# Half-height key and value products in pairs, and shared layer norms in two attention prologues

## What was changed

In a2 the weights of keys and values are loaded twice, into rows 0 to 63 and 64 to 127. The turned context holds two sequences one above the other, instead of being spread over four in 64 rows. Values of two sequences, and keys of two sequence pairs, are then products on the upper and the lower 64 rows, issued one after the other and into two banks. In both attentions the norms of group 0 are scaled by VectorE while POOL does those of group 1, with buffers of statistics for two groups; queries and keys for the first scores are made ahead of the other products of group 0, and a bank is taken in the order of use.

```diff
-        yT = sb("yT", [cy, BG * keys]) if not self_attn else zT
+        yT = sb("yT", [P, BG // 2 * keys]) if halves else zT
...
+            def take(pe, what, g, i=0):
+                if len(taken) >= NB:
+                    signal, count = emptied(*taken[-NB])
+                    pe.wait_ge(signal, count)
+                bank_of[what, g, i] = ring[len(taken) % NB]
+                taken.append((what, g, i))
+                return bank_of[what, g, i]
...
             # make_v
-                nc.tensor.matmul(bank[0:keys, :], yT[:, bcols(b, keys)], aw.wv[:, :],
-                                 start=True, stop=True).then_inc(v_mm, 1)
+                elif b % 2 == 0:
+                    for half in range(2):
+                        bank = take(pe, "v", g, b + half)
+                        rows = slice(half * cy, (half + 1) * cy)
+                        nc.tensor.matmul(bank[0:keys, :], yT[rows, bcols(b // 2, keys)], aw.wv[rows, :],
+                                         start=True, stop=True).then_inc(v_mm, 1)
...
             # make_k
-                nc.tensor.matmul(bank[:, 0:BG * keys], aw.wk[:, bcols(c)], yT[:, :],
-                                 start=True, stop=True).then_inc(k_mm, 1)
+                elif c % 2 == 1:
+                    banks = [take(pe, "k", g, c - 1 + half) for half in range(2)]
+                    for i in range(2):
+                        for half in range(2):
+                            rows = slice(half * cy, (half + 1) * cy)
+                            product = nc.tensor.matmul(banks[half][:, bcols(i, 2 * keys)],
+                                                       aw.wk[rows, bcols(c - 1 + i)], yT[rows, :],
+                                                       start=True, stop=True)
+                            if i == 1:
+                                product.then_inc(k_mm, 1)
...
             # ScalarE, take_k
+                elif c % 2 == 1:
+                    for half in range(2):
+                        act.wait_ge(k_mm, g * HC + c + half)
+                        bank = bank_of["k", g, c - 1 + half]
+                        for i in range(2):
+                            cc = c - 1 + i
+                            dst = k[g % 2][:, cc, :].rearrange("p (b o t) -> p b o t", o=2, t=keys)[:, :, half, :]
+                            src = bank[:, bcols(i, 2 * keys)].rearrange("p (b t) -> p b t", t=keys)
+                            last = nc.scalar.activation(dst, src, ACT.Identity, bias=aw.bk[:, cc:cc + 1])
+                        last.then_inc(k_done, 1)
...
             # VectorE, prologue
-            for g in range(2):
-                first_stats(g, g)
-                first_aggr(g)
-                first_var(g)
-                second_stats(g, g)
-                second_aggr(g)
-                second_var(g)
-                if g == 0:
-                    for b in range(BG):
-                        take_v(0, b, 0, ring[2])
+            first_stats(0)
+            first_aggr(0)
+            if self_attn:
+                first_stats(1)
+                first_aggr(1)
+                dve.wait_ge(rstd_done, 1)
+                normed(z, lambda b: xin[0][:, b, :], mv[0], rstd[0], P, xhat_done)
+                ...  # times ln1_g, plus ln1_b, into x1
+                second_stats(0)
+                second_aggr(0)
+                dve.wait_ge(rstd2_done, 1)
+                normed(z, lambda b: x1[:, b, :], mv2[0], rstd2[0], P, z_done)
+            else:
+                second_stats(0)
+                second_aggr(0)
+                dve.wait_ge(rstd_done, 1)
+                normed(z, lambda b: w.xr[:, batch_cols(0, b)], mv[0], rstd[0], P, z_done)
+                dve.wait_ge(rstd2_done, 1)
+                normed(yn, lambda b: yin[0][:, b, :], mv2[0], rstd2[0], keys, y_done)
+                ...  # statistics of group 1
...
             # POOL, prologue of a1
-            for g in range(2):
-                first_norm(g, g)
-                if self_attn:
-                    affine(g)
-                residuals(g)
-                second_norm(g, g)
+                first_power(1)
+                first_norm(1)
+                second_power(0)
+                residuals(0)
+                affine(1)
+                second_power(1)
+                second_norm(1)
+                residuals(1)
```

More of the change, by code:

```diff
@@ L212, in attention @@
     aw = w.attn[name]
[L214 to L221, removed]
+    SB = 4
+    NB = 8 - SB
+    halves = not self_attn
     with ExitStack() as ctx:
@@ L246, in attention @@
         yn = sb("yn", [keys, BG, cy]) if not self_attn else None
[L247 to L254, removed]
+        st = [sb(f"st{i}", [P, BG, 6]) for i in range(2)]
+        mv = [sb(f"mv{i}", [P, BG, 2]) for i in range(2)]
+        veps = [sb(f"veps{i}", [P, BG]) for i in range(2)]
+        rstd = [sb(f"rstd{i}", [P, BG]) for i in range(2)]
+        st2 = [sb(f"st2{i}", [P, BG, 6]) for i in range(2)]
+        mv2 = [sb(f"mv2{i}", [P, BG, 2]) for i in range(2)]
+        veps2 = [sb(f"veps2{i}", [P, BG]) for i in range(2)]
+        rstd2 = [sb(f"rstd2{i}", [P, BG]) for i in range(2)]
         z = sb("z", [P, BG, C])
         zT = sb("zT", [C, TOK])
-        yT = sb("yT", [cy, BG * keys]) if not self_attn else zT
+        yT = sb("yT", [P, BG // 2 * keys]) if halves else zT
         q = [sb(f"q{i}", [P, HC, TOK]) for i in range(2)]
@@ L268, in attention @@
         oT = [sb(f"oT{i}", [P, HC, TOK]) for i in range(2)]
-        ps_s = [ps(f"ps_s{j}") for j in range(HPC)]
+        ps_s = [ps(f"ps_s{i}") for i in range(SB)]
         ring = [ps(f"ring{i}") for i in range(NB)]
@@ L335, in wait_for_bank, with score_bank @@
[L335 to L351, removed]
+        def score_bank(n, j):
+            return ps_s[(n * HPC + j) % SB]
@@ L380, in _, with turn_z @@
         def _(pe):
-            def turn_z(g, bank):
+            def turn_z(g):
                 pe.wait_ge(z_done, g + 1)
+                bank = take(pe, "z", g)
                 for b in range(BG):
@@ L387, in turn_z, with turn_y @@
                 last.then_inc(z_mm, 1)
-            def turn_y(g, bank):
+            def turn_y(g):
                 pe.wait_ge(y_done, g + 1)
+                bank = take(pe, "y", g)
                 for b2 in range(BG // 2):
@@ L394, in turn_y, with make_v @@
                 last.then_inc(y_mm, 1)
-            def make_v(g, b, bank):
-                if b == 0:
-                    pe.wait_ge(zT_done if self_attn else yT_done, g + 1)
-                nc.tensor.matmul(bank[0:keys, :], yT[:, bcols(b, keys)], aw.wv[:, :],
-                                 start=True, stop=True).then_inc(v_mm, 1)
-            def make_q(g, c, bank):
+            def make_v(g, b):
+                if not halves:
+                    if b == 0:
+                        pe.wait_ge(zT_done, g + 1)
+                    bank = take(pe, "v", g, b)
+                    nc.tensor.matmul(bank[0:keys, :], yT[:, bcols(b, keys)], aw.wv[:, :],
+                                     start=True, stop=True).then_inc(v_mm, 1)
+                elif b % 2 == 0:
+                    if b == 0:
+                        pe.wait_ge(yT_done, g + 1)
+                    for half in range(2):
+                        bank = take(pe, "v", g, b + half)
+                        rows = slice(half * cy, (half + 1) * cy)
+                        nc.tensor.matmul(bank[0:keys, :], yT[rows, bcols(b // 2, keys)], aw.wv[rows, :],
+                                         start=True, stop=True).then_inc(v_mm, 1)
@@ L403, in make_q, with make_k @@
+            def make_q(g, c):
                 if c == 0:
                     pe.wait_ge(zT_done, g + 1)
+                bank = take(pe, "q", g, c)
                 nc.tensor.matmul(bank[:, :], aw.wq[:, bcols(c)], zT[:, :], start=True, stop=True).then_inc(q_mm, 1)
-            def make_k(g, c, bank):
-                nc.tensor.matmul(bank[:, 0:BG * keys], aw.wk[:, bcols(c)], yT[:, :],
-                                 start=True, stop=True).then_inc(k_mm, 1)
-            def scores(g, c, p):
-                n = g * HC + c
+            def make_k(g, c):
+                if not halves:
+                    bank = take(pe, "k", g, c)
+                    nc.tensor.matmul(bank[:, 0:BG * keys], aw.wk[:, bcols(c)], yT[:, :],
+                                     start=True, stop=True).then_inc(k_mm, 1)
+                elif c % 2 == 1:
+                    if c == 1:
+                        pe.wait_ge(yT_done, g + 1)
+                    banks = [take(pe, "k", g, c - 1 + half) for half in range(2)]
+                    for i in range(2):
+                        for half in range(2):
+                            rows = slice(half * cy, (half + 1) * cy)
+                            product = nc.tensor.matmul(banks[half][:, bcols(i, 2 * keys)], aw.wk[rows, bcols(c - 1 + i)],
+                                                       yT[rows, :], start=True, stop=True)
```

(206 more changed lines are left out.)

355 lines of the change are left out of this document (134 added, 221 removed).

## The program it belongs to

```python
def _mha(x, y, ..., causal):
    xn = _ln(x, lnx_g, lnx_b)
    yn = _ln(y, lny_g, lny_b)
    q = jnp.einsum('bsc,hcd->bhsd', xn, wq)          # 16 heads of 32
    k = jnp.einsum('btc,hcd->bhtd', yn, wk)
    v = jnp.einsum('btc,hcd->bhtd', yn, wv)
    a = jax.nn.softmax(jnp.einsum('bhsd,bhtd->bhst', q, k) * D ** (-0.5), axis=-1)
    if causal:
        a = a * mask                                  # after the softmax
    o = jnp.einsum('bhst,bhtd->bhsd', a, v)
    x_out = x + o @ li1_w + li1_b
    h = jax.nn.gelu(_ln(x_out, ln3_g, ln3_b) @ li2_w + li2_b, approximate=False)
    return x_out + h @ li3_w + li3_b
x = _ln(xx, ln1_g, ln1_b)
x = x + _mha(x, x, ..., causal=True)                  # a1: y has 128 channels
x = _ln(x, ln2_g, ln2_b)
x = x + _mha(x, ctx, ..., causal=False)               # a2: y has 64 channels, 77 tokens
# then the gate, and x + gate * mixture_of_experts(layernorm(x))
```

## Baseline

| | before |
|---|---|
| median of 3 runs | 1993.61 us (1991.55 to 1999.49) |
| profiled execution, its own time | 1993.18 us |
| its span | 1991.5 us |
| TensorE (PE) busy | 1709.8 us, 86% |
| VectorE (DVE) busy | 1346.3 us, 68% |
| ScalarE (ACT) busy | 1277.3 us, 64% |
| GpSimd (POOL) busy | 834.5 us, 42% |
| mean granted clock of TensorE | 0.938 |

### Profiler output for the unedited kernel

One profiled execution on the slowest core, in us unless ns is written; L12 is line 12 of the kernel. 1 busy time (PEld: TensorE's weight loads), 2 busy tenths in 40 slices (PEclk: granted clock), 3 DMA queues, 4 the chain that ended last, 5 costly groups with the idle time before them and its releaser, 6 DMA issues. The chain is left out here.

```text
span 1991.5 us, 51143 instructions
## 1 busy us (share of the span) xinstructions
PE 1709.8 (86%) x17080; PEld 1285.9 (65%) x17080; DVE 1346.3 (68%) x3698; ACT 1277.3 (64%) x5559; POOL 834.5 (42%) x923
## 2 busy tenths in 40 slices
PE   2699999999996996799999999997998059999970
PEld 2366666666665664367676666675776049999970
DVE  1388888888886675377777777776676525676651
ACT  0488888888885442388888888884554037666650
POOL 4444354444411467333232323211222277775526
PEclk9899999999998998599999999998999569999995
DMA  3000000005200000000000000003100023434332
GB/s 85 12 7 13 7 9 10 7 13 160 60 2 2 1 1 4 4 3 5 4 5 4 5 4 5 2 2 94 41 27 22 19 84 117 120 113 123 103 86 80
DMA packets 111280, 72.96 MB, mean 37 GB/s; under 512 B 18208, under 2 KB 104224, under 8 KB 111072
## 3 DMA queue, kind: packets, MB, share of 16 engines
q1 hardware_dynamic: 97552, 46.92, 8.3%
q0 software_dynamic: 9824, 21.78, 3.8%
q10 hardware_dynamic: 3696, 1.58, 0.3%
HBM read 36.68 MB, written 33.55 MB: 35 GB/s over the span
## 5 line engine op out<-in xcount | busy, mean ns | idle before, releaser
L578 ACT ACTIVATE a_e<-a_ps_s,a_nmax 128x128 f32<-128x128 f32 (+1 forms) x2048 | 679.2, 387 | 149.9 <-DVE a_nmax L677 149.5
L578 ACT ACTIVATION_READ_ACCUMULATOR a_e<-a_ps_s,a_nmax 128x1 f32 x2048 | 506.2, 247 | 0.0
L430 PEld LDWEIGHTS a_ring<-ident,a_e 128*128 128x128 f32 (+1 forms) x2048 | 227.3, 145 | 214.1 <-issue 175.7
L677 DVE TENSOR_REDUCE a_nmax<-a_ps_s 128x4 f32<-128x512 f32 (+1 forms) x512 | 274.0, 576 | 132.0 <-PE a_ps_s L422 132.0
L430 PE MATMUL a_ring<-ident,a_e 128*128 128x128 f32 (+1 forms) x2048 | 331.5, 285 | 9.9 <-ACT a_e L578 5.2
L843 POOL COPY a_rden_wide<-a_rden 128x512 f32<-128x512 f32 x128 | 78.0, 610 | 459.1 <-DVE a_rden L696 459.0
L1587 ACT ACTIVATE moe_h<-moe_ps_h,moe_w 128x128 f32<-128x128 f32 x640 | 183.1, 369 | 100.4 <-PE moe_ps_h L1541 96.2
L690 DVE COPY a_eT<-a_ring 77x512 f32<-77x512 f32 x256 | 174.2, 681 | 38.8 <-PE a_ring L430 33.1
L686 DVE TENSOR_TENSOR a_eT<-a_ring,later 128x512 f32<-128x512 f32 x256 | 173.6, 683 | 28.9 <-PE a_ring L430 28.8
L422 PEld LDWEIGHTS a_ps_s<-a_k,a_q 32*128 32x128 f32 x4096 | 127.9, 188 | 79.1 <-issue 43.0
L1541 PE MATMUL moe_ps_h<-moe_xT,moe_w 128*128 128x128 f32 x1280 | 171.3, 277 | 6.1 <-ACT moe_xT L1577 4.7
(11 more groups left out here) (186 smaller groups left out, 3009.0 us busy)
## 6 DMA issues: line engine op xcount, KB each, us to landing
x_slots<-zeros SPq DMA_DIRECT2D x4, 2560.0 KB, 20.6
moe_x<-x_slots SPq DMA_DIRECT2D x160, 64.0 KB
y_slots<-moe_y SPq DMA_DIRECT2D x160, 64.0 KB
a_xin<-in_x SPq DMA_DIRECT2D x16, 256.0 KB, 2.8
a2m_xin<-in_x SPq DMA_DIRECT2D x16, 256.0 KB, 3.0
out<-xr POOLq DMA_DIRECT2D x8, 512.0 KB, 4.7
w<-in_W SPq DMA_DIRECT2D x1, 2048.0 KB
w<-in_W SPq DMA_DIRECT2D x8, 256.0 KB
```

What stands on the lines that cost most here:

```text
L430: last = nc.tensor.transpose(bank[0:keys, bcols(b)], e[:, j, b, :], w.ident[:, :])
L578: last = nc.scalar.activation(e[:, j, b, :], ps_s[j][:, bcols(b, keys)], ACT.Exp, bias=nmax[:, j, b:b + 1], accum_out=den[:, c * HPC + j, ...
L677: nc.vector.tensor_reduce(nmax[:, j, :], s, axis=AX.X, op=ALU.max, negate=True).then_inc(maxed, 1)
```

## Expected

The prediction took TensorE as the bound where the change acts on the second attention. Its loop's 38 us plus the prologues' 19 and 12 us made 69 us, so 1993.6 - 69 = about 1925 us, range 1898 to 1950.

## Timing with the edit

The kernel now needs 3.9% less time.

| | before | after |
|---|---|---|
| median, lowest to highest of 4 runs each | 1992.77 us (1991.55 to 1999.49) | 1915.70 us (1913.81 to 1919.86) |
| ratio, 95% interval | | 0.9609 (0.9583 to 0.9636) |
| profiled execution: its time, its span | 1993.18, 1991.5 us | 1913.81, 1912.1 us |
| mean granted clock of TensorE | 0.938 | 0.951 |

What follows compares the result with a forecast made beforehand.

Steps and rivals of the forecast that it cites:

- TensorE is the bound in the second attention's loop: Second attention's loop: TensorE busy 296.7 of 300 us, ScalarE 245.0 and VectorE 232.7, at full clock.
- The halves overlap: Second attention's paired 64-row key and value products: perfect overlap takes 0.93 us off a quarter-group; 0.75 us counted on.
- The sign that the prediction took for it: Score row, products in different rows: 1,120 records of 277 ns are busy for only 39.6 us, 35 ns each.
- A quarter-group gets 0.6 us shorter: Second attention's loop: ScalarE comes near with 7.0 us of work a quarter-group, so 64 x 0.6 = 38 us saved.
- The first prologue gives 19 us: Before the first attention's loop: group 0 ready about 6 us earlier, TensorE's 14.6 us idle nearly vanishes; together 19 us.
- The second prologue gives 12 us: Before the second attention's loop: 3.5 us wait for yn, earlier first norms and paired products at half clock, about 12 us.
- The first attention's loop keeps its work and order: First attention's steady part: work and order unchanged, so no term in the forecast sum.

## Afterwards

### Why the prediction was right, and where its terms missed

The kernel took 1915.7 us, which lies inside the range of 1898 to 1950 us, 9 us under the 1925 us named. The main cause is the one forecast: in the second attention, key and value products that use 64 rows each, put on the two halves of TensorE's 128 rows, run at the same time. With everything else of the change kept and both products of a pair put on the same rows, the kernel took 1959.6 us instead of 1915.7, and a group (4 of the 64 sequences) of the second attention 34.00 us instead of 31.75; before it was 33.99 us. With single products in place of pairs it took 1964.1 us. So the pairs are worth 48 us of the 77, 38 us in the second attention's loop and 9 us in its prologue; the new order of work in both prologues and a wait that fell away in the first attention make up the rest.

- **TensorE is the bound in the second attention's loop.** Right: TensorE was busy 296.7 of 300 us, and with ScalarE's work there cut from 245 to 196 us in 300, the kernel before kept its 33.99 us a group.
- **The halves overlap, seen from the score products on 32 rows; perfect overlap takes 0.93 us off a quarter-group, counted at 0.75.** The overlap is complete: a pair of value products takes 1.09 us, as long as one did alone (1.08), and 1.94 us when both use the same rows. The busy time of both fell by 0.93 us a quarter-group (4 heads of a group); counted from start to the next start it fell by 0.85 us. This agrees with the Trainium skill, "TensorEngine Tiling (Array Packing)", section Theoretical Speedup, which has up to a factor of 2 for a contraction of 64 rows or less; here it is 1.94/1.09 = 1.8. The sign that the prediction took for it was weak: it compared the 277 ns of one score record with the 35 ns that each adds to the busy time, but turns on all 128 rows show such a gap too: in the same 300 us 563 of them lasted 284 ns each and were busy for 91.1 us, 0.16 us each. Only per column is there a difference: 0.46 ns for a score record of 77 columns, 1.26 ns for a turn of 128.
- **A quarter-group gets 0.6 us shorter, 38 us in all, as ScalarE comes near.** The size was right (0.56 us; the loop lost 36.8 us), the reason was not, so that the size came out is luck. Without the sums of the exponentials ScalarE was busy 211 us of 300 instead of 260, and a group still took 31.75 us. What TensorE waits for in the trace is POOL's widened copy of the reciprocals, 7.4 us in 300, and VectorE's copies of turned exponentials, 2.9 us. Before, a key product of 0.78 us in every quarter-group stood in front of those turns, and the widened reciprocals were ready at least 0.37 us ahead; now every second quarter-group has no key product there. Of three such waits in a group, one comes from the chain of copy, reciprocal and widening alone; the widening of the other two began only when POOL's layer norms had ended. Of the 3.4 us of a group that the products gave up, 0.8 us went to counted idle time and 0.4 us to waits that run beneath the end of the last turn and don't count as idle.
- **The first prologue gives 19 us: group 0 ready 6 us earlier, and the 14.6 us wait gone.** It gave 15.0 us, and the term that was too large is the 6 us. The wait of TensorE for the second group's z (the normed input of the queries) is gone, but z of group 0 was turned only 0.9 us earlier (50.91 against 51.83 us). The first statistics began 1.9 us later, and VectorE waited 2.5 us for the power of its second norm, which stood behind POOL's norm of group 1, and then took 3.28 us for it where the first norm took 1.11. With all norms of group 0 back on POOL the wait stayed away, and this prologue was 4.0 us longer from its first statistics on, of which up to 2.4 us are TensorE's clock: with the first attention as changed, two other kernels took 33.0 and 33.6 us here instead of 31.2. So the wait does not hang on who scales group 0. In the trace before, POOL was idle 16.8 us until VectorE had taken group 1's statistics, which stood behind the copies of group 0's values; that this order is what removed the wait is read from the trace, and was not tried by itself.
- **The second prologue gives 12 us.** It gave 19.4 us, the term most under-sized. With single products it was 9.1 us longer than with pairs, so 10.3 us come from the order of work and the norms; with group 0's norms back on POOL it was 3.9 us longer. Pairs also met an earlier full clock: the queries that took 2.07 us each before ran partly at full clock after.
- **The first attention's loop keeps its work and order.** This step failed: its loop lost 7.8 us, 0.38 us in each group (34.46 to 34.08 us). TensorE takes its four PSUM banks in a fixed order, and the old order kept a place for a turn of the context that the first attention doesn't have. With that place put back a group took 34.44 us again, and the kernel 1919.6 us.

By the spans, 79 us went where 69 were forecast: the second prologue gave 7 us more, the first attention's loop 8 us that no term had, the first prologue 4 us and the second loop 1 us less. So the misses are 15 us one way and 5 us the other, and that they partly offset each other is luck.

### What to carry to other kernels

Where a product uses 64 rows of TensorE, look for a second one that can use the other 64: where TensorE was 99% busy, a pair of value products took 1.09 us and one alone 1.08. Before counting all of it, look for what other engines did under the longer product (here copy, reciprocal and widening, done 0.37 to 0.65 us ahead), and for other work queued on those engines (here POOL's norms ahead of the widening), since both come out as waits. When sizing the gain, count from the start of a product to the start of the next one, not by busy time. And read a prologue by what keeps the second group back: with the norms of the first group back on the slower engine, the first prologue was still 12.9 us shorter than before, from its first statistics on.

### What the runs showed of the hardware

- **VectorE waited out two operations of POOL.** Four norms of 128x128 on VectorE took 1.11 us at 40.98 us, 0.34 us each, while POOL computed a power of 128x4 elements. At 47.58 us the same four took 3.28 us: the first one alone 2.51 us, ending at 50.01 us, and the others 0.33 us each. POOL had started to add rows of 128x512 at 47.53 us, and its second such addition ended at 50.00 us. So this is one instruction held until POOL was done, and no slower rate. This fits the Trainium skill, "GPSIMD Engine Reference", section 8 (Key points), by which POOL shares its interfaces to on-chip memory with VectorE and contends with those of VectorE's instructions that run in a 2-port mode or read two inputs from that memory; in which mode the norms ran, no run here shows.
- **A step between products on 128 rows and on fewer rows costs 0.09 us.** In the kernel after, four turns of exponentials on 128 rows that start at 1107.67 us are followed after 0.59 us by value products on 64 rows, and four that start at 1109.28 us after 0.50 us by queries on 128 rows. Before a product on 64 or 32 rows the last turn was followed after 0.20 us in all cases without a wait, before one on 128 rows after 0.11 us, in both kernels. No run here shows what the time goes to.
- **TensorE came to full clock at different points of the same prologue.** In the second prologue before, the granted clock, 0.50 for 1.2 GHz and 1.00 for 2.4, was still 0.50 some 20 us after the first turn of z, in a window that TensorE was busy all through; after, it was 0.73 from 6 to 12 us after the first turn of z, 0.99 in the next 6 us and 0.72 in those behind them, with TensorE less busy (windows view, before and then after):

```profile
812.00:818.00 6.00, 6.00 (x9) 2.06 (x9) 0.69 (x1) 1.83 (x3) 0.00 (x0) 0.50 0.00 0
```
```profile
777.00:783.00 6.00, 5.01 (x40) 2.06 (x42) 1.28 (x2) 1.41 (x5) 6.00 (x9) 0.73 0.01 2
783.00:789.00 6.00, 4.17 (x22) 1.89 (x18) 4.05 (x15) 4.00 (x8) 1.16 (x2) 0.99 0.05 12
```

  With single products and the new prologue it was 0.50 until 36 us after the first turn of z. With both products of a pair on the same rows it was 0.50 for the first 22 us behind that turn, and with pairs and all norms of group 0 on POOL for the first 14 us. Part of what pairs give in a prologue is this earlier clock; how much is not separated here.
